# A windowed-attention layer on 8 cores: the first pair's projection moved, split by GpSimd and parted over two steps

**Profiler page.** The page is one execution under the profiler, slowest core; times in us unless marked ns, Lnnn a source line. Parts: engine busy times, 40 slices in busy tenths (PEclk is TensorE's granted clock), DMA queues, the critical chain, the costliest instruction groups (busy, mean ns, idle before and its releaser), DMA issues.

```text
span 548.8 us, 10117 instructions; the slowest of 8 cores (540.1 to 548.8 us)
## 1 busy us (share of the span) xinstructions
PE 492.3 (90%) x3324; PEld 471.7 (86%) x3324; DVE 338.8 (62%) x923; ACT 313.4 (57%) x693; POOL 303.3 (55%) x406
## 2 busy tenths in 40 slices
PE   5498888887887888999999999999999999999991
PEld 3387777776777877999999999999999999999991
DVE  8689999999797645235365274374474845735324
ACT  4388888888788444454443544544545445455540
POOL 5988888886455001455365464554654646546451
PEclk9689999999899755999999999999999999999996
DMA  8644555554223202101011020020020200000000
GB/s 207 160 118 99 115 115 128 141 111 105 47 66 98 82 15 81 30 1 32 0 34 52 1 78 7 1 85 1 2 85 0 77 2 1 26 1 27 1 26 21
DMA packets 21204, 31.24 MB, mean 57 GB/s; under 512 B 2622, under 2 KB 11966, under 8 KB 21152
## 3 DMA queue, kind: packets, MB, share of 16 engines
q1 hardware_dynamic: 21152, 30.60, 21.3%
HBM read 16.48 MB, written 6.89 MB: 43 GB/s over the span
## 4 chain that ended last, share of the span: by engine, by line
PE 68%; DVE 19%; issue 4%; ACT 3%; DMA 3%; POOL 2%; SPq 1%; DVEq 0%; POOLq 0%; ACTq 0%
PE bank L594 26%; PE bank L607 26%; DVE conv L821 5%; DVE nscore L863 4%; PE bank L544 4%; PE bank L514 2%; PE bank L446 2%; PE bank L570 2%; PE bank L484 2%; ACT prob L709 2%; DVE x_in L887 2%; DVE k_all L848 1%; DMA q_stack<-q_lo 1%; PE bank L573 1%; PE bank L497 1%
## 5 line engine op out<-in xcount | busy, mean ns | idle before, releaser
L1085 POOL TENSOR_TENSOR k_room<-x_in,h_hi 128x392 fp32r<-128x392 f32 (+2 forms) x144 | 148.0, 1028 | 148.9 <-ACT x_in L750 143.5
L747 ACT ACTIVATE h_hi<-bank,vecs 128x392 fp32r<-128x392 f32 (+2 forms) x144 | 80.4, 559 | 161.4 <-PE bank L594 161.3
L594 PE MATMUL bank<-z_hi,w1h 128*128 128x392 f32 (+2 forms) x288 | 95.7, 332 | 1.0 <-DVE z_lo L969 0.9
L594 PE MATMUL bank<-z_lo,w1h 128*128 128x392 f32 (+2 forms) x288 | 94.0, 326 | 0.0
L594 PE MATMUL bank<-z_hi,w1l 128*128 128x392 f32 (+2 forms) x288 | 93.9, 326 | 0.0
L607 PE MATMUL bank<-h_hi,w2h 128*128 128x392 f32 (+2 forms) x288 | 93.6, 325 | 0.0
L607 PE MATMUL bank<-k_room,w2h 128*128 128x392 f32 (+2 forms) x288 | 93.5, 325 | 0.0
L607 PE MATMUL bank<-h_hi,w2l 128*128 128x392 f32 (+2 forms) x288 | 93.4, 324 | 0.0
L750 ACT ACTIVATE x_in<-bank,vecs 128x392 f32<-128x392 f32 (+2 forms) x144 | 79.3, 551 | 0.0
L514 PE MATMUL bank<-vt,probt 98*98 98x98 f32 x576 | 68.7, 268 | 0.0
L709 ACT ACTIVATE prob<-nscore,nmax 98x196 f32<-98x196 f32 x144 | 57.8, 452 | 11.3 <-DVE nmax L863 10.4
(11 more groups left out here) (107 smaller groups left out, 885.0 us busy)
## 6 DMA issues: line engine op xcount, KB each, us to landing
x_in<-in_xa SPq DMA_DIRECT2D x12, 294.0 KB, 5.2
k_room<-k_all SPq DMA_DIRECT2D x24, 147.0 KB, 2.5
proj_in<-relu_d SPq DMA_DIRECT2D x9, 392.0 KB, 3.5
relu_d<-relu SPq DMA_DIRECT2D x18, 147.0 KB, 4.1
q_stack<-q_hi SPq DMA_DIRECT2D x24, 98.0 KB, 2.0
y<-in_xr SPq DMA_DIRECT2D x4, 392.0 KB, 5.2
out<-r SPq DMA_DIRECT2D x4, 392.0 KB, 2.7
y<-in_xr SPq DMA_DIRECT2D x4, 336.0 KB, 3.4
```

The costliest lines, as they stand in the source:

```text
L594: mm = pe.matmul(hid[f % 2][:, 0:T], w[:, k, f * P:(f + 1) * P], x[:, k, :], start=n == 0, stop=n == 3 * KT - 1)
L747: act.activation(h_hi[:, b % HRING, 0:T], hid[f % 2][:, 0:T], ACT.Gelu, bias=col("b1", f)).then_inc(a_g, 1)
L1085: pool.tensor_tensor(h_lo[:, b % HRING, 0:T], h_f[b % 3][:, 0:T], h_hi[:, b % HRING, 0:T].bitcast(F32), ALU.subtract).then_inc(g_hl, 1)
```

**Old kernel.**

| | before |
|---|---|
| median of 3 runs | 548.44 us |
| the profiled execution's own time | 550.6 us |
| its span, slowest core (core 1) | 548.8 us |
| spans of the cores 0 to 7 | 540.1, 548.8, 546.9, 541.7, 548.0, 541.9, 542.6, 542.8 us |
| mean granted TensorE clock, cores 0 to 7 | 0.977, 0.947, 0.947, 0.962, 0.947, 0.962, 0.962, 0.962 |
| core 1, busy: PE, DVE, ACT, POOL | 492.3, 338.8, 313.4, 303.3 us |
| chain that ended last, core 1 | PE 68%, DVE 19%, issue 4%, ACT 3%, DMA 3% |

**Task.**

```python
# src: 16 x 256 x 40 x 40, cut into windows of 14 x 14 (padded), 4 heads in cascade
for i in range(4):
    feat = feat + chunks[i]                       # the head before feeds the next one
    q, k, v = split(conv1x1(feat, Wqkv[i], bqkv[i]), [16, 32])
    q = depthwise5x5(q, Wdw[i], bdw[i])
    attn = softmax(q.T @ k * SCALE + bias[i])
    feat = v @ attn.T                             # 64 channels of the window
    feats.append(feat)
src2 = conv1x1(relu(concat(feats)), Wproj, bproj)
x = layernorm_channels(src + src2, norm1_w, norm1_b)      # norm 1
h = conv1x1(gelu(conv1x1(x, Wfc1, bfc1)), Wfc2, bfc2)     # 256 -> 2048 -> 256
out = layernorm_channels(x + h, norm2_w, norm2_b)         # norm 2
```

**Modification.** GpSimd makes both passes of the split of the first pair's projection input, behind its last convolution taps; VectorE no longer does. The projection writes the banks `kb` and `front` instead of `front` and `qps`. It is done in two parts, in steps 64 and 65, at the end of TensorE's step; before, both parts were in step 65, right behind the scores of that step. The statistics on TensorE stand one step earlier (67, 69, 71 for 68, 70, 72); VectorE's parts of the norm keep nearly their steps. FC1's blocks begin in bank 1 instead of bank 3, with the waits changed to match.

```diff
@@ -100,10 +100,11 @@
     POOL_ORDER += [("own", tap_number + 2)] if tap_number + 2 < POOL_TAPS else []
 CONV_STEPS, POOL_STEPS = DVE_TAPS + 2, 2 * POOL_TAPS - 1 + ACT_TAPS
-LN0 = UNITS - 7
-LN0_PROJ, LN0_STATS, LN0_SQUARE = LN0, (LN0 + 3, LN0 + 5, LN0 + 7), LN0 + 3
-LN0_VEC = {LN0 - 3: ("copy",), LN0 - 1: ("rest",), LN0 + 1: ("add",), LN0 + 2: (0, 1, 2), LN0 + 3: (3,), LN0 + 4: (4,), LN0 + 5: (5,),
-           LN0 + 6: (6, 7), LN0 + 7: (8,), LN0 + 8: (9, 10), LN0 + 9: (11, 12)}
+LN0 = UNITS - 8
+LN0_PROJ, LN0_STATS, LN0_SQUARE = (LN0, LN0 + 1), (LN0 + 3, LN0 + 5, LN0 + 7), LN0 + 4
+LN0_VEC = {LN0 + 1: ("add0",), LN0 + 2: ("add1", 0), LN0 + 3: (1, 2), LN0 + 4: (3,), LN0 + 5: (4,), LN0 + 6: (5,),
+           LN0 + 7: (6, 7), LN0 + 8: (8,), LN0 + 9: (9, 10), LN0 + 10: (11, 12)}
 FC2_LAG = 3
@@ -247,7 +248,7 @@
         MIX_T = 512 - 3 * DV - MOVED
         mix_t = [m[0:HALF, MIX_T:MIX_T + 4 * DV].rearrange("p (a c) -> p a c", a=4) for m in mix]
-        hid, acc, stat_bank = (bank[3], bank[1]), (front, qps), (bank[0], bank[2])
+        hid, acc, stat_bank = (bank[1], bank[3]), (front, qps), (bank[0], bank[2])
         s_wq, s_vec, s_wk, s_wv = sem("wq_loaded"), sem("vecs_loaded"), sem("wk_loaded"), sem("wv_loaded")
@@ -298,7 +299,7 @@
         def proj_bank(p, c):
-            return acc[c] if p == 0 else mix[c]
+            return (kb, front)[c] if p == 0 else mix[c]
         def stats_bank(p, which):
             return front if which == 1 and p == 0 else stat_bank[which - 1]
@@ -522,20 +523,23 @@
                     mm = pe.transpose(mix[pair % 2][:, HALF * n:HALF * (n + 1)], attended[pair % 2][:, P * n:P * (n + 1)], ident[:, :])
                 mm.then_inc(p_b, 1)
-            def proj(p):
+            def proj(p, *parts):
                 rows, cols, _ = KINDS[KIND_OF[p]]
                 T = tokens(p)
                 pe.wait_ge(v_pj, p * 2 + 2)
-                if p == 0:
-                    pe.wait_ge(a_v, TURNS * CHUNKS)
-                    pe.wait_ge(v_qs, TURNS * 2)
-                elif p == 1:
+                if p == 1:
                     pe.wait_ge(a_r, TURNS * GROUP)
-                else:
+                elif p > 1:
                     pe.wait_ge(v_y, p * KT)
-                for c in range(KT):
+                for c in parts:
+                    if p == 0:
+                        pe.wait_ge(g_split, 1)
+                        if c == 0:
+                            pe.wait_ge(v_ks, TURNS * CHUNKS)
+                        else:
+                            pe.wait_ge(a_v, TURNS * CHUNKS)
                     n = 0
                     for kk in range(KT):
                         hi, lo = (x[:, kk, :, :].rearrange("p h (a b) -> p h a b", a=WR)[:, :, 0:rows, 0:cols]
@@ -582,10 +586,9 @@
                 if b == 0:
                     pe.wait_ge(g_split, len(pieces))
+                if b == 1:
                     pe.wait_ge(a_pt, UNITS)
-                if b == 1:
-                    pe.wait_ge(v_ks, TURNS * CHUNKS)
                 if b >= 2:
                     pe.wait_ge(a_g, 2 * (b - 1))
                 n = 0
@@ -618,14 +621,14 @@
                     k_product(t, K_AT.index(k))
                 if t and k in V_AT:
                     v_product(t, V_AT.index(k))
-                if s == LN0_PROJ:
-                    proj(0)
                 if 0 <= s - TRANSPOSE_LAG < UNITS:
                     transposes(s - TRANSPOSE_LAG)
                 if 0 <= s - ATTEND_LAG < UNITS:
                     attend(s - ATTEND_LAG)
                 if ended(s - TURN_LAG):
                     turn_back((s - TURN_LAG) // 2)
+                if s in LN0_PROJ:
+                    proj(0, LN0_PROJ.index(s))
                 if s in LN0_STATS:
                     stats(0, LN0_STATS.index(s), 1)
@@ -634,7 +637,7 @@
                     if p < NPAIRS:
                         fc1(p, f)
                     if p + 1 < NPAIRS and f == PROJ_AT:
-                        proj(p + 1)
+                        proj(p + 1, 0, 1)
                     b = p * FB + f - FC2_LAG
                     if 0 <= b < NPAIRS * FB:
                         fc2(b // FB, b % FB)
@@ -899,10 +902,10 @@
                         dve.wait_ge(v_pj, p * 2 + 1)
                         dve.tensor_tensor(x, x.bitcast(F32), hi.bitcast(F32), ALU.subtract).then_inc(v_pj, 1)
-            def add_proj(p):
+            def add_proj(p, *parts):
                 T = tokens(p)
                 dve.wait_ge(s_xr[p % 2], 16 * (p // 2 + 1))
-                for c in range(KT):
+                for c in parts:
                     dve.wait_ge(p_proj, p * KT + c + 1)
                     yc = kt3(y[p % 2], T)[:, c, :]
                     dve.scalar_tensor_tensor(yc, proj_bank(p, c)[:, 0:T], col("bproj", c), yc, ALU.add, ALU.add).then_inc(v_y, 1)
@@ -987,14 +990,12 @@
                 if b and not b.last:
                     next_feat(b, p)
                 for part in LN0_VEC.get(s, ()):
-                    if part == "copy":
+                    if part == "add0":
                         dve.wait_ge(g_split, len(pieces))
-                        proj_split(0, 0)
-                    elif part == "rest":
-                        proj_split(0, 1)
-                    elif part == "add":
-                        add_proj(0)
+                        add_proj(0, 0)
+                    elif part == "add1":
+                        add_proj(0, 1)
                     else:
                         norm(0, 1, part)
@@ -1006,7 +1007,7 @@
                     read_sums(p - 1)
                     norm(p - 1, 2, 0, 1, 2)
                 if ln1:
-                    add_proj(p + 1)
+                    add_proj(p + 1, 0, 1)
                     norm(p + 1, 1, 0, 1, 2)
                 for parts in ((3,), (4,), (5,), (6, 7), (8,), (9, 10)):
                     if ln2:
@@ -1054,6 +1055,13 @@
                 pool.wait_ge(g_split_hi, n + 1)
                 pool.tensor_tensor(lo, src, hi.bitcast(F32), ALU.subtract).then_inc(g_split, 1)
+            def first_proj_split():
+                x, hi = (a[:, :, :, :].rearrange("p a b n -> p (a b n)") for a in (proj_in[0], proj_hi))
+                pool.wait_ge(s_pin[0], 16)
+                pool.tensor_scalar(hi, x.bitcast(F32), 1.0, 0.0, ALU.mult, ALU.add).then_inc(v_pj, 1)
+                pool.wait_ge(v_pj, 1)
+                pool.tensor_tensor(x, x.bitcast(F32), hi.bitcast(F32), ALU.subtract).then_inc(v_pj, 1)
             def rsqrt(p, which):
                 steps, done, at = (v_l1, g_p1, 6) if which == 1 else (v_l2, g_p2, 8)
                 q = tokens(p) // 4
@@ -1067,6 +1075,8 @@
             for t in ALL_TURNS:
                 conv_taps(t)
+                if t.t == TURNS - 1:
+                    first_proj_split()
                 for n in range(PER_TURN * t.t, min(PER_TURN * (t.t + 1), len(pieces))):
                     split_piece(n)
             rsqrt(0, 1)
```

**Estimate beforehand.** Short handovers between VectorE and TensorE near attention's end were taken to set FC1's start, and so the end. Input 2.5, statistics about 4 and parting about 1 make 7.5 us; with clock 0.5, 548.4 minus 8 gives 540.4 us, range 536 to 546.

**Effect.** Change in run time: -2.5%.

| | before | after |
|---|---|---|
| median time | 549.25 us (4 runs) | 535.39 us (4 runs, 534.26 to 538.83) |
| ratio, 95% interval | | 0.9752 (0.9719 to 0.9785) |
| profiled execution: time, span of the slowest core | 550.6, 548.8 us (core 1) | 538.83, 537.0 us (core 3) |
| spans of the cores | 540.1 to 548.8 us | 529.8 to 537.0 us |
| input landed to FC1's first product, slowest core | 36.2 us | 22.0 us |

The kernel became 13.9 us faster, 2.5%. The profiled execution of after is the slowest of its four; the other three took 534.26 to 536.2 us.

The account below looks back on a forecast made before the run.

Parts of the forecast that it names:

- The end moves with FC1's start, 334.6 us follow.: From FC1's start to the end: TensorE stays full, so about 334.6 us follow on both core 1 and core 0.
- GpSimd takes 0.95 and 1.96 us, and TensorE waits for it for up to 1 us; 2.5 us gained.: At the projection input: VectorE's 2.14 us wait and both split passes go; split ends near 180.9 instead of 182.7; 2.5 us.
- Of the 6.2 us of waits for the first two statistics about 4 come back: In the norm: statistics ahead of the scores shorten VectorE's 2.99 and 3.25 us waits; its own chain stays; about 4 us.
- the parting of the projection gives 1 us: At the projection: a read of scores passes between its two halves, about 1 us gained.
- these two terms: The forecast gains of about 4 us from the statistics' waits and about 1 us from parting the projection.
- The clock gives 0.5 us, since one of eight cores will still lose it in the norm.: After 180 us: fewer holes may let slow cores keep more clock, but one of eight probably loses it; 0.5 us.
- a lead of 8.5 us of core 0 over core 1: After 180 us: core 1's clock falls to about half; core 0 keeps most of its clock and is 8.5 us ahead.
- The other side, 551.5 us: Split to FC1: TensorE waits for GpSimd, score reads held up, clock halved everywhere; 551.5 us; slower by over 0.5%: chance 0.04.
- 8 were forecast: Whole change, ahead of FC1: the summed gain of 8 us, from 548.4 to 540.4 us.

**Why the forecast of 540.4 us had the direction right and was 5.0 us short.**

In what follows "the landing" is the moment at which GpSimd or VectorE, having waited for the DMA, starts to split the input of the projection, and `vcol` is VectorE's first read of the second statistic of norm 1.

**Main cause.** Three groups of instructions on TensorE, the statistics of norm 1, moved one step ahead. They used to stand behind the scores of the step in which VectorE, which itself had those scores to read, was already waiting for them. With this alone the kernel before took 540.15 us, ratio 0.9834: 9 of the 14 us. With everything changed but the statistics left in their old steps it took 543.37 us for 535.39; there even the cores that kept full or nearly full clock up to 20 us after the landing reached `vcol` 3.2 us later, so the order pays by itself, besides what it does for the clock. The waits of 2.99 and 3.25 us on VectorE vanished, and TensorE's clock no longer fell in the middle of the norm (15 to 20 us after the landing it was 1.00 on every core, for 0.55 to 0.84 on six of eight before).

**Second cause.** GpSimd splits the input in VectorE's place. Alone it took the kernel to 546.17 us (0.9936), 3.5 us; put back on VectorE in the kernel after, it took 540.17 us for 535.39. The two alone multiply to 0.9771, within the interval of the whole, 0.9752 (0.9719 to 0.9785). In the stretch from the landing to FC1's first product, which became 11.8 us shorter in the mean of the eight cores, they take 7.5 and 3.5 us. What is left, the projection one step earlier, in two parts and in other banks, makes the last 0.8 us; of this only the parting was tried by itself.

The same stretch in three pieces, by the traces, on the slowest core and on the core that kept most of its clock:

| piece | before, core 1 | before, core 0 | after, slowest core |
|---|---|---|---|
| landing to the projection | 6.3 | 6.1 | 2.8 |
| projection to `vcol` | 20.5 | 15.8 | 11.4 |
| `vcol` to FC1's first product | 9.4 | 9.4 | 7.7 |
| whole, us | 36.2 | 31.3 | 22.0 |

Point by point:

- *The end moves with FC1's start, 334.6 us follow.* Right for the slowest core: 334.8 us.
- *GpSimd takes 0.95 and 1.96 us, and TensorE waits for it for up to 1 us; 2.5 us gained.* The durations were 0.85 and 1.85 us and the wait 0.3 to 1.2 us. On the slow cores the projection began 2.8 us after the landing for 6.3 us: 3.5 us gained, so 1 us was missing. With GpSimd's split alone it began 3.8 to 4.2 us after the landing, so the split gives about 2.3 us of it, and the rest came with the projection's earlier place. VectorE's own passes for pair 1 took 0.56 and 0.98 us: GpSimd is 1.9 times slower in the subtraction and still wins, as it had nothing else to do (in the kernel before it stood idle for 28.62 us there on core 1, up to 204.93 us).
- *Of the 6.2 us of waits for the first two statistics about 4 come back, and the parting of the projection gives 1 us.* Both waits went entirely, but the 6.2 us were read on a core at half clock; on core 0 they were 1.61 and 1.76 us, 3.4 together. From the projection to `vcol` core 0 gained 4.3 us, near the 5 that these two terms make. With both parts of the projection in one step the stretch was 0.45 us longer: that is the parting's share, not 1 us.
- *Nothing was counted for the third statistic.* It too stood behind a unit's products. The piece from `vcol` to FC1 went from 9.4 to 7.7 us on every core. In the kernel with everything changed but the statistics, one core was at full clock in this piece and took 8.4 us: by this one core about 0.7 us is the order, 1.0 the clock.
- *The clock gives 0.5 us, since one of eight cores will still lose it in the norm.* **This is the step that failed most.** Before, the stretch took 31.3 us on core 0 and 36.2 us on core 1 with the same instructions: 4.9 us that go with the clock (0.83 and 0.66 in the first 10 us after the landing, 1.00 and 0.55 in 15 to 20 us), and about 1.0 us more in the last piece, in which both were at half for most of the time (0.62 and 0.50 over the piece). I had named a lead of 8.5 us of core 0 over core 1 (of which 3.6 us is only that its input landed earlier) and yet counted 0.5. I treated the fall as chance that some core always draws. The runs showed that it goes with what the change removes. With GpSimd's split, no core fell in the first 10 us after the landing (before: 8); with the statistics earlier, none fell in 15 to 20 us (before: 6). With both, the stretch was 22.0 us on all eight cores.
- *The other side, 551.5 us (given without a sum) with TensorE in line behind GpSimd and the clock halved.* It did not come: TensorE's idle time there was 0.3 to 1.2 us and the clock stayed at 1.00.

So of the 14.2 us that the slowest core's stretch lost, 8 were forecast. The clock makes over 5 of the 6 that are missing (4.9 and 1.0, less the 0.5 counted).

How the clock and a hole hang together at the landing was tried apart: with only a wait for the input added to VectorE in the kernel after, four cores kept the full clock (idle 1.2 to 1.4 us) and took 23.4 us, and four fell to 0.50 (idle 1.3 to 2.5 us) and took 25.0 to 26.2 us. So a hole there cost more than its own length where the clock fell: the four that fell took 1.6 to 2.8 us more than the four that did not, with at most 1.3 us more of idle time. Why a core with 1.29 us fell and one with 1.36 us did not isn't settled. Nor is which hole sets off the fall in the norm: on the slowest core before, the clock fell at about 193.5 us, behind holes of 0.98 and 0.59 us, and the hole of 1.70 us that VectorE's wait for the first statistic left came only after it, up to 198.13 us.

What limits now: the slowest core is the one on which the input lands last, 180.24 us for 174.5 on the quickest. What spreads those landings was not looked into.

**What to carry to other kernels.**

Where two in-order engines hand work back and forth in steps, ask for each small product that another engine waits for whether it stands before or behind the next large hand-over in its own queue: three such groups of products one step earlier gave two thirds of this gain, with no work added. When some cores of one program run at a lower clock, compare the same stretch on the cores, from one event to another and not from the start, and look for the holes ahead of the fall. If the change closes them, count the whole difference between the cores as gain; here there were two falls, and each needed its own remedy. A wait read on a core at half clock contains some of the clock's cost (2.99 and 3.25 us on core 1 for 1.61 and 1.76 us on core 0): read it on a core at full clock as well before adding the two. And an idle engine that is nearly twice as slow (here 1.85 us for 0.98) may be the right place for work that stands in front of others' work.

**What the runs showed of the hardware that was not expected.**

- TensorE's granted clock fell from 1.00 to 0.50 (products of 392 columns took 0.53 in place of 0.34 us) after idle times of only 1.3 to 2.5 us at the landing, in stretches where it had been at 1.00. The length of the one idle time did not decide: with only a wait for the input added to VectorE, a core with 1.29 us fell and one with 1.36 us did not; with only the statistics earlier, a core with 1.61 us fell and one with 1.91 us did not.
- The stretch from the landing to FC1's first product repeats to 0.06 us over eight cores (21.98 to 22.04 us) once the clock stays up, and spreads over 4.9 us (31.3 to 36.2) where it doesn't.
- The clock did still fall after the change, at the start of FC1, on five of eight cores (0.72 in 200 to 205 us on core 3). That has no effect on the stretch ahead of FC1, but the rest took 334.6 to 334.8 us on those five and 333.2 or 333.3 on the three that kept the clock. Before, no core kept it there (0.65 to 0.70 in the first 5 us of FC1), and all took 334.5 to 334.8.
